# Moving the later index spreads from SyncE's queue to ScalarE's, one transfer per unit, in a cross-attention and table-FFN kernel

## The chip, the cores and the metric

The kernel runs on one core of one Trainium2 chip. The metric is device time in microseconds (us) of one execution; 300.24 us is the median of three runs of the kernel before.

## What is computed

The input is x (4 x 256 tokens of 256 features, so 1024 rows) and a context of the same size. Two residual blocks follow each other:

```
x = x + tanh(g_xattn) * xattn(layernorm(x), ctx)
x = x + tanh(g_ffn)   * ffn(layernorm(x))

xattn: q = x Wq + bq; k, v = ctx Wkv + bkv; 16 heads of 16 features; every query sees all 1024 keys
       q, k rounded to 127 steps per row and head, v to 127 steps per feature
       p = softmax(q k^T / 4), rounded to 255 steps of its row maximum; out = (p v) Wp + bp
ffn:   w = lut[idx] for gate, up (688 x 256) and down (256 x 688); lut has 16 entries
       out = (silu(x gate^T) * (x up^T)) down^T
```

So the weights of the FFN don't come as numbers but as three matrices of indices (0 to 15) into a table of 16 entries, and the kernel has to decode them.

## The kernel before

The 1024 rows are eight tiles t of 128 queries. A **unit** u = 16 t + h is one head h of one tile; there are 128 units, and every engine's program is a loop over them. In a unit TensorE makes the scores (128 queries by 1024 keys, line 1004), VectorE finds the row maximum (line 818), ScalarE takes the exponential and leaves it as 16-bit numbers in SBUF (line 632), SyncE's queue transposes a **pair** of units by DMA (line 339), and TensorE multiplies with v (line 1030), six units behind the scores (LAG = 6). All order is written out by hand with semaphores.

Up to unit 43 there are two banks of scores, so VectorE can be at most two units ahead of ScalarE. Up to there the exponentials of a pair lie in one of three buffers, named `work` in the trace, and their transposes in one of three more, named `work`, `ctxT_sb` and `zq_both` in turn (NPAIR = 3). ScalarE may not overwrite a buffer before its transpose has landed: the exponential of unit 2p waits for the transpose of pair p-3 (`probsT_landed` in `exp_unit`), and TensorE's product with v waits for its own pair's.

Beside this, units 1 to 41 decode the FFN's weights in 30 **pieces** (PIECE_AT): VectorE compares the indices with two numbers per partition and marks hits (line 809, `marks<-spread,group_sb`), TensorE multiplies the marks with the table's entries (line 1093), ScalarE copies the result out of PSUM (line 641, `parts`), and GpSimd adds three parts. The marks need the indices of a piece on all 128 partitions, eight copies of each row of 16. This copying is the **spread**: matrix m of the indices is cast to 16 bits by ScalarE, written to DRAM (`keep_indices`, line 352, semaphore `kept[m]`), and read back into `spread[m % 2]` with each row repeated (`spread_indices`, line 362). A matrix is spread in two or three column parts (CHUNKS), and each part takes three transfers (SPREAD_PARTS): one to 64 partitions and two to 32. The marks of a piece wait until all three transfers of its part have landed (`in_spread[m][c]`).

Before the change all 21 transfers of the seven parts are issued by SyncE. The first two parts of matrix 0 go out before the loop, its third part after the transposes of v, and the four others at units 5, 11, 17 and 24 (SPREADS), the three transfers of a part one behind the other. The transposes of pairs and of queries (`qT`, line 331) go through the same queue, in order.

Of the kernel before, what the change touches and what calls it, by code (L numbers as in the profile page):

```python
# [6 lines left out]
def gated_cross_attention_and_lut_ffn(  # L7
# [40 lines left out]
    VG = P // IR  # L48
# [12 lines left out]
    PIECES = [(m, a, min(PG, GS - a), P) for m in range(2) for a in range(0, GS, PG)] + \  # L61
# [1 line left out]
    NP = len(PIECES)  # L63

    CHUNKS = ((0, 2 * PG * C, 5 * PG * C, IC), (0, 4 * PG * C, IC), (0, IC // 2, IC))
    SPREADS = {5: (1, 0), 11: (1, 1), 17: (2, 0), 24: (2, 1)}

    PIECE_AT = {1 + 4 * i // 3: i for i in range(NP)}
    PARTS = PG * CC * IR
# [11 lines left out]
    with ExitStack() as ctx:  # L81
# [21 lines left out]
        spread = [sb(f"spread{i}", [P, IC], bf16) for i in range(2)]  # L103
# [108 lines left out]
        s = {n: sem(n) for n in names}  # L212
# [4 lines left out]
        kept = [sem(f"kept{m}") for m in range(MATS)]  # L217
        in_spread = [[sem(f"in_spread{m}_{c}") for c in range(len(CHUNKS[m]) - 1)] for m in range(MATS)]

        idx_dram = nc.dram_tensor("idx_dram", [MATS, IR, IC], bf16, kind="Internal").ap()  # L220
# [60 lines left out]
        def decode_bank(i):  # L281
# [4 lines left out]
        SPREAD_PARTS = ((slice(0, IR), slice(0, VG // 2), P // 4),  # L286
                        (slice(0, IR // 2), slice(VG // 2, VG), 0),
                        (slice(IR // 2, IR), slice(VG // 2, VG), 3 * P // 4))
        KEEPS = {1: 1, 4: 2}

        def key_bank(b):
            return (A[:, :], B[:, :], S[2][:, 0:2 * C], S[2][:, 2 * C:4 * C])[b]

# [9 lines left out]
        @block.sync  # L303
        def _(sp):
            sp.dma_start(ctxT_sb[:, 0, :], ctxT[0:P, :]).then_inc(in_ctx, 16)
            sp.dma_start(ctxT_sb[:, 1, :], ctxT[P:C, :]).then_inc(in_ctx, 16)
            sp.dma_start(x_sb[:, 0, :], x[0:P, :]).then_inc(s["in_x0"], 16)
            sp.dma_start(idx_sb[0], idx[0, :, :]).then_inc(in_idx[0], 16)
            for rows, groups, first in SPREAD_PARTS:
                sp.dma_start(entry[first:first + 4 * (rows.stop - rows.start), :], lut[groups, :].unsqueeze(0).broadcast_to(  # L310
                    [rows.stop - rows.start, VG // 2, VP])).then_inc(s["in_entry"], 16)
            sp.dma_start(group_sb[:, :], group).then_inc(s["in_entry"], 16)

            def transpose_keys(b):
                if b < 2:
                    sp.wait_ge(s["kparts_ready"], b + 1)
                else:
                    sp.wait_ge(s["klo_ready"], b + 1)
                sp.dma_start_transpose(keysT[:, :, b * P:(b + 1) * P].bitcast(u16),
                                       work[:, 2 * b:2 * b + 2, :].rearrange("p a n -> p (a n)")).then_inc(s["kT_landed"], 16)  # L320

            def transpose_v(m):
                sp.wait_ge(s["vint_ready"], V_ORDER.index(m) + 1)
                sp.dma_start_transpose(vint[:, :, m * P:(m + 1) * P].bitcast(u16),
                                       vTint[:, m, :].bitcast(u16)).then_inc(s["vint_landed"], 16)

            def transpose_q(n):
                sp.wait_ge(s["qparts_ready"], n + 1)
                if n >= 2:
                    sp.wait_ge(s["scores_ready"], (n - 1) * H)  # L330
                sp.dma_start_transpose(qT[n % 2][:, :, :].bitcast(u16),
                                       qparts[:, :, :, :, :].rearrange("p h r e d -> p (h r e d)").bitcast(u16)).then_inc(qT_landed[n % 2], 16)

            def transpose_probs(p):
                sp.wait_ge(s["probs_ready"], 2 * p + 2)
                i, before = pair_buffer(p), pair_before(p)
                if before is not None:
                    sp.wait_ge(s["pv_ready"], 2 * (before + 1))
                sp.dma_start_transpose(probsT[i].rearrange("p j b n -> p (j b) n"),
                                       probs[i].rearrange("p j n -> p (j n)")).then_inc(probsT_landed[i], 16)  # L340

            def transpose_last(u):
                p, j = divmod(u, 2)
                i = pair_buffer(p)
                sp.wait_ge(s["probs_ready"], u + 1)
                if j == 0:
                    sp.wait_ge(s["pv_ready"], 2 * (pair_before(p) + 1))
                sp.dma_start_transpose(probsT[i][:, j, :, :], probs[i][:, j, :]).then_inc(s["last_landed"] if j else probsT_landed[i], 16)  # L348

            def keep_indices(m):  # L350
                sp.wait_ge(s["idx16_ready"], m + 1)
                sp.dma_start(idx_dram[m, :, :].rearrange("a b -> (a b)").rearrange("(p n) -> p n", p=P),
                             idx16[:, m, :]).then_inc(kept[m], 16)

            def spread_indices(m, c):
                sp.wait_ge(kept[m], 16)
                if m >= 2:
                    sp.wait_ge(s["hot_ready"], len([q for q in PIECES if q[0] <= m - 2]))
                cols = slice(CHUNKS[m][c], CHUNKS[m][c + 1])
                for rows, groups, first in SPREAD_PARTS:  # L360
                    n = rows.stop - rows.start
                    sp.dma_start(spread[m % 2][first:first + 4 * n, cols], idx_dram[m, rows, cols].unsqueeze(1).broadcast_to(
                        [n, VG // 2, cols.stop - cols.start])).then_inc(in_spread[m][c], 16)

            def store(t):
                sp.wait_ge(s["res_ready"], t + 1)
                sp.dma_start(out[t * P:(t + 1) * P, :], x_sb[:, t, :]).then_inc(s["stored"], 16)

            keep_indices(0)
            spread_indices(0, 0)  # L370
            for b in range(KB):
                transpose_keys(b)
            transpose_q(0)
            for m in range(1, MATS):
                sp.dma_start(idx_sb[m], idx[m, :, :]).then_inc(in_idx[m], 16)
            spread_indices(0, 1)
            for m in V_ORDER:
                transpose_v(m)
            spread_indices(0, 2)
            for u in range(NU):  # L380
                t, h = divmod(u, H)
                if u >= NU - 2:
                    transpose_last(u)
                elif u % 2:
                    transpose_probs(u // 2)
                if u in KEEPS:
                    keep_indices(KEEPS[u])
                if u in SPREADS:
                    spread_indices(*SPREADS[u])
                n = queries_at(u - 8)  # L390
                if n is not None:
                    transpose_q(n)
                if t >= 3 and h == STORE:
                    store(t - 3)
            for t in range(NT - 3, NT):
                store(t)
            sp.wait_ge(s["stored"], 16 * NT)
# [164 lines left out]
        def _(act):  # L562
# [87 lines left out]
            def store_yT(p):  # L650
                act.wait_ge(s["yT_ready"], p + 1)
                if p:
                    act.wait_ge(s["gate_up_ready"], FG * p)
                nc.scalar.copy(yT[:, :, :].rearrange("p a b -> p (a b)"), AT).then_inc(s["yT_stored"], 1)  # L654
# [15 lines left out]
            def beside(u):  # L670
                t, h = divmod(u, H)
                if u - 2 in PIECE_AT:
                    store_parts(PIECE_AT[u - 2])
                if u in X_UNITS:
                    store_xnT(X_UNITS[u])
                if u + 1 in X_UNITS and u:
                    norm_x(range(*x_group(X_UNITS[u + 1])))
                if u in TO_16_BITS:
                    indices_to_16_bits(TO_16_BITS[u])
                n = queries_at(u - 1)  # L680
                if n is not None:
                    store_qz(n)
                if t >= 2 and h == YTR:
                    store_yT(t - 2)
                for g in range(FG):
                    if t >= 2 and h == GST[g]:
                        store_gate_up(t - 2, g, B[:, :])
                if t and h == OST:
                    store_oT(t - 1)

            act.wait_ge(s["shift_ready"], 2)
            norm_x(range(*x_group(1)))
            for u in range(NU):
                exp_unit(u)
                beside(u)
            store_yT(NT - 2)
            store_gate_up(NT - 2, 0, S[0][:, 0:2 * GU_W])
            store_oT(NT - 1)
# [527 lines left out]
```

## Time and profile before

| what | value |
|---|---|
| median of three runs | 300.24 us (299.19 to 301.02) |
| profiled execution | 301.16 us, its span 299.4 us |
| busy share of the span | PE 81%, DVE 81%, ACT 69%, POOL 52% |
| DMA | 56.79 MB; queue q1 (SyncE's) 54.24 MB, queue q10 (ScalarE's) 2.10 MB |

The span has three stages: until about 39 us the keys, values and first queries are made; from there to about 147 us attention units and decoding run together; from 147 to about 270 us attention and the FFN of finished tiles run together, and the last 30 us finish the last tiles. The change touches units 0 to 27, which lie between 39 us and 110 us.

PE is TensorE, DVE VectorE, ACT ScalarE, POOL GpSimd; SPq and ACTq are the DMA issues of SyncE and ScalarE. An arrow `<-` after an idle time names what ended the wait.

### The profile page before, as it was taken

The page shows a single profiled execution, that of the slowest core. Times are in us where ns is not written, and L with a number is a line of the kernel's source. Part 1 is how long each engine was busy: PE and PEld are TensorE (multiplying, and loading weights), DVE is VectorE, ACT ScalarE, POOL GpSimd, SP SyncE. Part 2 cuts the span into 40 slices and gives each one's busy share as a digit, 9 for nine tenths or more (in the row PEclk, how much of TensorE's full clock was granted, in tenths as well). Part 3 has the DMA queues.
Part 4 walks back from the last instruction along what each step waited for, and adds up shares of the span by engine and source line. Part 5 has one row for each costly group of instructions (what it writes and reads, how often), then busy time and mean ns, then how long its engine had stood idle before and what let it go on. Part 6 is the DMA issues. An engine that isn't in the chain of part 4 may idle for free. (4 is left out here: it accounts for less than half of the span.)

```text
span 299.4 us, 7199 instructions
## 1 busy us (share of the span) xinstructions
PE 243.3 (81%) x2672; PEld 170.1 (57%) x2672; DVE 241.8 (81%) x501; ACT 206.5 (69%) x386; POOL 154.7 (52%) x287
## 2 busy tenths in 40 slices
PE   6996068773947577997999999899999989998986
PEld 5752033542524344675567657666667656677874
DVE  4798997993698868998899899899899899873232
ACT  0534088592648574868979979979988988966222
POOL 1576454761286234976676457447447533533320
PEclk9999555557566557599999999999999999999799
DMA  7659999999999999999689999999997999997001
GB/s 260 200 177 191 216 315 222 231 219 195 255 157 244 200 230 207 190 136 190 118 181 228 200 204 195 205 207 212 217 222 164 178 242 192 191 198 155 8 0 36
DMA packets 166710, 56.79 MB, mean 190 GB/s; under 512 B 161554, under 2 KB 164756, under 8 KB 166036
## 3 DMA queue, kind: packets, MB, share of 16 engines
q1 hardware_dynamic: 164096, 54.24, 93.1%
q10 hardware_dynamic: 2580, 2.10, 2.1%
q8 instruction: 21, 0.34, 0.4%
q14 instruction: 13, 0.11, 0.1%
HBM read 13.85 MB, written 2.11 MB: 53 GB/s over the span
## 5 line engine op out<-in xcount | busy, mean ns | idle before, releaser
L818 DVE TENSOR_SCALAR_CACHE_REDUCE ctxT_sb<-S 128x1024 f16<-128x1024 f32 x128 | 153.0, 1219 | 25.1 <-PE S L1004 24.4
L632 ACT ACTIVATE work<-S,ebias 128x1024 uint16<-128x1024 f32 x86 | 95.7, 1114 | 38.9 <-DVE ctxT_sb L818 20.5
L1004 PE MATMUL S<-keysT,qT 64*128 64x512 f16 x256 | 56.4, 439 | 24.2 <-ACT work L632 14.0
L632 ACT ACTIVATE spread<-S,ebias 128x1024 uint16<-128x1024 f32 x42 | 46.5, 1111 | 3.7 <-DVE ctxT_sb L818 3.6
L1004 PEld LDWEIGHTS S<-keysT,qT 64*128 64x128 f16 x256 | 12.5, 95 | 44.0 <-ACT work L632 20.4
L506 POOL TENSOR_TENSOR vT<-vT 128x256 f32<-128x256 f32 x21 | 15.3, 729 | 41.5 <-ACT vT L666 41.5
L482 POOL TENSOR_TENSOR parts<-parts 128x160 f32<-128x160 f32 (+3 forms) x30 | 16.5, 551 | 38.6 <-ACT parts L641 38.6
L809 DVE TENSOR_SCALAR marks<-spread,group_sb 128x1280 bf16<-128x1280 bf16 (+3 forms) x60 | 34.2, 612 | 2.0 <-PE S L1093 1.1
L1062 PE MATMUL B<-yT,wg 128*128 128x128 f32 x144 | 25.8, 302 | 1.2 <-ACT vT L666 0.6
L1093 PE MATMUL S<-pickers,marks 128*128 128x48 bf16 (+1 forms) x536 | 24.7, 207 | 0.0
L1093 PEld LDWEIGHTS S<-pickers,marks 128*128 128x128 bf16 (+1 forms) x536 | 22.2, 113 | 3.6 <-issue 3.1
L1062 PEld LDWEIGHTS B<-yT,wg 128*128 128x128 f32 x144 | 19.2, 194 | 6.0 <-ACT yT L654 2.4
L1062 PE MATMUL B<-yT,wu 128*128 128x128 f32 x144 | 22.4, 279 | 0.0
L1030 PE MATMUL A<-vint,work 128*128 128x16 f16 x240 | 10.7, 172 | 13.5 <-DMA work<-work 9.1
L1030 PEld LDWEIGHTS A<-vint,work 128*128 128x128 f16 x240 | 8.3, 99 | 20.7 <-issue 10.7
L1062 PEld LDWEIGHTS B<-yT,wu 128*128 128x128 f32 x144 | 19.4, 196 | 0.0
L1074 PE MATMUL B<-wd,vT 128*128 128x256 f32 x72 | 18.5, 393 | 0.0
L493 POOL TENSOR_SCALAR nt<-rs,half 128x1 f32<-128x1 f32 x21 | 7.6, 363 | 19.8 <-DVE rs L847 18.4
L1030 PEld LDWEIGHTS A<-vint,spread 128*128 128x128 f16 x336 | 11.8, 96 | 9.4 <-issue 7.8
L632 ACT ACTIVATION_READ_ACCUMULATOR work<-S,ebias 128x1 f32 x86 | 17.1, 199 | 0.0
L510 POOL TENSOR_TENSOR vT<-vT 128x256 f32<-128x256 f32 x21 | 15.4, 732 | 1.7
L1030 PE MATMUL A<-vint,spread 128*128 128x16 f16 x336 | 14.8, 170 | 1.6 <-DMA spread<-spread 0.8
(157 smaller groups left out, 455.0 us busy)
## 6 DMA issues: line engine op xcount, KB each, us to landing
spread<-idx_dram SPq DMA_DIRECT2D x2, 688.0 KB
spread<-idx_dram SPq DMA_DIRECT2D x4, 344.0 KB
idx_dram<-idx SPq DMA_DIRECT2D x3, 344.0 KB, 4.5
ctxT_sb<-ctxT SPq DMA_DIRECT2D x2, 512.0 KB, 3.8
out<-x_sb SPq DMA_DIRECT2D x8, 128.0 KB, 2.3
spread<-idx_dram SPq DMA_DIRECT2D x3, 320.0 KB
x_sb<-x ACTq DMA_DIRECT2D x1, 896.0 KB, 13.1
spread<-idx_dram SPq DMA_DIRECT2D x1, 736.0 KB
```

Source lines behind the costliest of these rows:

```text
L482: pool.tensor_tensor(part(0), part(0), part(1), ALU.add).then_inc(s["sum_step"], 1)
L493: pool.tensor_scalar(nt1[:, :], a[:, :], a[:, 0:1], half2[:, 0:1], ALU.mult, ALU.mult).then_inc(s["newton_step"], 1)
L506: pool.tensor_tensor(gu[:, 1, :], gu[:, 0, :], gu[:, 1, :], ALU.mult).then_inc(s["gated_ready"], 1)
L510: pool.tensor_tensor(h, h, gu[:, 1, :], ALU.mult).then_inc(s["h_ready"], 1)
L632: nc.scalar.activation(probs[pair_buffer(p)][:, j, :], score_buffer(u)[:, :], ACT.Exp, bias=ebias[u % 3][:, :], scale=-1.0, accum_out=psum ...
L809: last = nc.vector.tensor_scalar(target, source, group_sb[:, v:v + 1], None, ALU.is_equal)
L818: nc.vector.tensor_scalar(junk[:, u % 2, :], score_buffer(u)[:, :], math.log(PMAX), None, ALU.add, ALU.min, accum_out=ebias[u % 3][:, :]). ...
L1004: last = nc.tensor.matmul(score_buffer(u)[:, c * HALF:(c + 1) * HALF], qT[t % 2][c * R:(c + 1) * R, h, :], keysT[c * R:(c + 1) * R, h, :], ...
L1030: last = nc.tensor.matmul(O[:, h * D:(h + 1) * D], probsT[pair_buffer(p)][:, j, i, :].bitcast(fp16), vint[:, i, h * D:(h + 1) * D], start= ...
L1062: last = nc.tensor.matmul(bank[:, half + j * P:half + (j + 1) * P], w[:, k, c * P:(c + 1) * P], yT[:, k, :], start=(k == 0), stop=(k == CC ...
L1074: last = nc.tensor.matmul(down_bank(p), h[:, c * P:(c + 1) * P], wd[:, c, :], start=(c == 0), stop=(c == FCH - 1))
L1093: last = nc.tensor.matmul(target, hot[i % HOTS][v][:, first:first + rows], pickers[:, v, :, :], start=(v == 0), stop=(v == VP - 1))
```

## The change

The third part of matrix 0 and both parts of matrices 1 and 2, fifteen transfers in all, are taken out of SyncE's program and put into ScalarE's, so they go through ScalarE's DMA queue. ScalarE issues one transfer of a part at the end of each of three successive units. The units move a little as well: the parts start at units 1, 6, 11, 17 and 25. The waits that stood ahead of the transfers (`kept[m]`, and for matrix 2 that matrix 0's marks are made) move with them to ScalarE and are made ahead of each transfer. The sources, destinations, sizes and semaphores of the transfers are as before.

```
-    SPREADS = {5: (1, 0), 11: (1, 1), 17: (2, 0), 24: (2, 1)}
+    SPREADS = {1: (0, 2), 6: (1, 0), 11: (1, 1), 17: (2, 0), 25: (2, 1)}
...
+        def spread_part(m, c, rows, first):
+            cols, n = slice(CHUNKS[m][c], CHUNKS[m][c + 1]), rows.stop - rows.start
+            return (spread[m % 2][first:first + 4 * n, cols],
+                    idx_dram[m, rows, cols].unsqueeze(1).broadcast_to([n, VG // 2, cols.stop - cols.start]))
...
# SyncE
             def spread_indices(m, c):
                 sp.wait_ge(kept[m], 16)
-                if m >= 2:
-                    sp.wait_ge(s["hot_ready"], len([q for q in PIECES if q[0] <= m - 2]))
...
-            spread_indices(0, 2)
             for u in range(NU):
...
-                if u in SPREADS:
-                    spread_indices(*SPREADS[u])
...
# ScalarE
+            def spread_indices(m, c, i):
+                rows, groups, first = SPREAD_PARTS[i]
+                act.wait_ge(kept[m], 16)
+                if m >= 2:
+                    act.wait_ge(s["hot_ready"], len([q for q in PIECES if q[0] <= m - 2]))
+                act.dma_start(*spread_part(m, c, rows, first)).then_inc(in_spread[m][c], 16)
...
             for u in range(NU):
                 exp_unit(u)
                 beside(u)
+                for i in range(len(SPREAD_PARTS)):
+                    if u - i in SPREADS:
+                        spread_indices(*SPREADS[u - i], i)
```

On SyncE, around the first part of matrix 1 (5120 columns), the queue held before, from the third pair of units on:

```order
L339 DMA_TRANSPOSE zq_both<-work 128x16x128
L362 DMA spread<-idx_dram 64x1x5120
L362 DMA spread<-idx_dram 32x1x5120 x2
L339 DMA_TRANSPOSE work<-work 128x16x128
L339 DMA_TRANSPOSE ctxT_sb<-work 128x16x128
L331 DMA_TRANSPOSE qT<-qparts 128x16x128
L339 DMA_TRANSPOSE zq_both<-work 128x16x128
```

Here the transpose of the fourth pair (`work<-work`) and all later ones stood behind the three transfers.

On SyncE now, at the same place (line numbers are six higher):

```order
L345 DMA_TRANSPOSE zq_both<-work 128x16x128
L345 DMA_TRANSPOSE work<-work 128x16x128
L345 DMA_TRANSPOSE ctxT_sb<-work 128x16x128
L337 DMA_TRANSPOSE qT<-qparts 128x16x128
L345 DMA_TRANSPOSE zq_both<-work 128x16x128
```

The transposes follow each other with nothing between them.

On ScalarE, the same stretch of units 6 to 8 before (exponential, then what stands beside it):

```order
L632 ACTIVATE work,psum_of_exp<-S,ebias 128x1024
L588 COPY xnT<-B 128x512
L632 ACTIVATE work,psum_of_exp<-S,ebias 128x1024
L641 COPY parts<-S 128x480
L632 ACTIVATE work,psum_of_exp<-S,ebias 128x1024
L641 COPY parts<-S 128x480
```

And units 6 to 8 on ScalarE now:

```order
L630 ACTIVATE work,psum_of_exp<-S,ebias 128x1024
L586 COPY xnT<-B 128x512
L694 DMA spread<-idx_dram 64x1x5120
L630 ACTIVATE work,psum_of_exp<-S,ebias 128x1024
L639 COPY parts<-S 128x480
L694 DMA spread<-idx_dram 32x1x5120
L630 ACTIVATE work,psum_of_exp<-S,ebias 128x1024
L639 COPY parts<-S 128x480
L694 DMA spread<-idx_dram 32x1x5120
```

Each unit's exponential and copy are followed by one of the three transfers, ahead of the next unit's exponential.

## Rows read from the trace of the kernel before

**Rows 1.** Windows of the stretch of the spreads; the second line names the columns.
```profile
core 0: us, PE busy (x) PEld busy (x) DVE busy (x) ACT busy (x) POOL busy (x), PEclk, DMA share, GB/s
39.00:69.00 30.00, 21.27 (x251) 13.42 (x251) 27.43 (x48) 23.06 (x41) 17.05 (x29) 0.53 1.09 235
69.00:77.00 8.00, 4.00 (x29) 2.23 (x29) 1.11 (x4) 3.89 (x8) 1.80 (x4) 0.61 1.19 215
77.00:91.00 14.00, 8.24 (x142) 5.51 (x140) 13.85 (x25) 7.56 (x15) 7.66 (x14) 0.62 1.18 207
91.00:103.00 12.00, 8.95 (x146) 5.75 (x146) 10.71 (x20) 7.70 (x14) 5.92 (x10) 0.64 1.07 211
103.00:115.00 12.00, 8.36 (x102) 5.70 (x103) 7.71 (x17) 8.04 (x16) 3.65 (x9) 0.50 1.20 228
```

**Rows 2.** Groups of instructions by line, ScalarE, 39 to 115 us: its exponentials.
```profile
line engine op names shapes xcount | busy us, mean ns | idle before us <-releasers
L632 ACT ACTIVATE work<-S,ebias 128x1024 uint16<-128x1024 f32 x30 | 33.6, 1119 | 25.7 <-DMA work<-work 12.5 <-DVE ctxT_sb L818 10.2 <-DMA ctxT_sb<-work 3.0
```

**Rows 3.** VectorE's waits, 69 to 115 us: total us, times, longest us.
```profile
DVE ctxT_sb L818 <- PE S L1004: 11.9, 5, 6.5
DVE marks L809 <- DMA spread<-idx_dram: 0.4, 1, 0.4
```

**Rows 4.** Timeline of SyncE's queue, 60 to 78 us.
```profile
start us, us, engine line op out<-in xcount [idle before <-releaser]
60.86 2.05 SPq L362 DMA_DIRECT2D spread<-idx_dram  x3
63.03 6.39 SPq L339 DMA_TRANSPOSE work<-work  x1
69.52 3.02 SPq L339 DMA_TRANSPOSE ctxT_sb<-work  x1
...
74.47 2.55 SPq L339 DMA_TRANSPOSE zq_both<-work  x1
```

**Rows 5.** Timeline of ScalarE, 66 to 74 us: the exponential of unit 12.
```profile
73.04 1.11 ACT L632 ACTIVATE work<-S,ebias 128x1024 uint16<-128x1024 f32 x1 [5.78 <-DMA work<-work]
```

**Rows 6.** Timeline of VectorE, 69 to 78 us: first marks of matrix 1, maximum of unit 14.
```profile
69.53 1.01 DVE L809 TENSOR_SCALAR marks<-spread,group_sb 128x1280 bf16<-128x1280 bf16 x2 [0.44 <-DMA spread<-idx_dram]
77.08 1.23 DVE L818 TENSOR_SCALAR_CACHE_REDUCE ctxT_sb<-S 128x1024 f16<-128x1024 f32 x1 [6.53 <-PE S L1004]
```

**Rows 7.** DMA issues, 61 to 68 us, last figure us from issue to landing.
```profile
work<-work SPq DMA_TRANSPOSE x1, 9.9
```

**Rows 8.** DMA, 68 to 77 us: rate in 40 slices, and issues with us to landing.
```profile
GB/s 91 276 82 151 92 53 258 289 290 291 289 286 232 207 184 64 0 6 9 9 63 288 291 288 289 291 275 284 286 283 283 283 289 263 224 265 247 205 226 210
...
ctxT_sb<-work SPq DMA_TRANSPOSE x1, 5.0
...
zq_both<-work SPq DMA_TRANSPOSE x1, 4.4
```

**Rows 9.** Transposes of `work`, 40 to 150 us: issue ns min/median/max; landing.
```profile
L339 SPq DMA_TRANSPOSE work<-work x8: 1318/5575/6928, 47.3 to 147.4; - x8
L339 SPq DMA_TRANSPOSE ctxT_sb<-work x7: 1849/2551/3133, 53.3 to 139.0; - x7
...
DMA to landing us min/median/max: 4.2/5.3/10.5
```

**Rows 10.** Line 362, all spreads: issue ns min/median/max.
```profile
L362 SPq DMA_DIRECT2D spread<-idx_dram x21: 600/655/1287, 19.5 to 109.9; - x21
```

**Rows 11.** Timeline of ScalarE's queue, 0 to 7.5 us: shortest and longest issue.
```profile
1.38 0.23 ACTq L564 DMA_DIRECT2D vT<-bq  x1
...
5.03 0.89 ACTq L571 DMA_DIRECT2D bp_sb<-bp  x1
```

**Rows 12.** Waits of SyncE's queue, 38 to 120 us: total us, times, longest us.
```profile
SPq L339 <- ACT work L632: 33.4, 12, 6.8
```

**Rows 13.** Transposes in and out of `spread`, 147 to 270 us: landing.
```profile
DMA to landing us min/median/max: 3.7/4.6/5.9
```

More of the change, by code:

```diff
@@ L356, in spread_indices @@
                 sp.wait_ge(kept[m], 16)
-                if m >= 2:
-                    sp.wait_ge(s["hot_ready"], len([q for q in PIECES if q[0] <= m - 2]))
-                cols = slice(CHUNKS[m][c], CHUNKS[m][c + 1])
                 for rows, groups, first in SPREAD_PARTS:
-                    n = rows.stop - rows.start
-                    sp.dma_start(spread[m % 2][first:first + 4 * n, cols], idx_dram[m, rows, cols].unsqueeze(1).broadcast_to(
-                        [n, VG // 2, cols.stop - cols.start])).then_inc(in_spread[m][c], 16)
+                    sp.dma_start(*spread_part(m, c, rows, first)).then_inc(in_spread[m][c], 16)
             def store(t):
```

## The prediction, made before the run

> **What bounds the kernel now.** I read the page's slices first to find the stage that the change touches, then the windows of that stage, then who waits for whom there, and last the timelines of the engines in one of its stalls.
>
> The fifteen moved transfers lie between 39 and 115 us (units 0 to 29). In this stretch of 76 us no engine is full [rows 1]: adding the five windows, DVE is busy 27.43 + 1.11 + 13.85 + 10.71 + 7.71 = 60.8 us, ACT 23.06 + 3.89 + 7.56 + 7.70 + 8.04 = 50.3 us, PE 50.8 us at a granted clock of 0.50 to 0.64. The reader is to see that DVE is nearly full where nothing stalls (27.43 of 30, 13.85 of 14) and almost idle in one window (1.11 of 8). So the stage is VectorE's, interrupted by stalls.
>
> The stalls come through ScalarE. Before its 30 exponentials of the stretch it idles 25.7 us, of which 12.5 + 3.0 = 15.5 us end with the landing of a transpose and 10.2 us with VectorE's maximum [rows 2]. The first kind is a buffer that isn't free. VectorE, which may be two units ahead, feels only what outlasts its lead: from 69 us on, five waits of 11.9 us in all for new scores [rows 3], and next to nothing before.
>
> The largest stall shows the chain. SyncE issues a part of matrix 1 at 60.86 us and then the transpose of pair 3, whose issue alone takes 6.39 us [rows 4] and which lands after 9.9 us [rows 7]; the next ones need 5.0 and 4.4 us [rows 8]. ScalarE wants the buffer of pair 3 at 67.3 us for unit 12, gets it after 5.78 us [rows 5], and VectorE loses 6.53 us before the maximum of unit 14 [rows 6]. Over the stage the transposes into `work`, whose turn mostly comes just behind a part, take 5.58 us to issue in the median, those into `ctxT_sb` 2.55 us [rows 9]. After the stage, with no spreads about, a transpose lands in 4.6 us, at most 5.9 [rows 13]. So a part costs the transpose behind it some 5 us (9.9 less 4.6 to 5.0).
>
> **The change part by part.**
>
> *SyncE loses fifteen issues*, 15 x 0.655 = 9.8 us [rows 10]. By itself I price that at nothing: the queue still waits 33.4 us for exponentials in the stage [rows 12]. What counts is that the transposes no longer stand behind a part's data.
>
> *The stall that goes.* Ceiling: the 11.9 us of VectorE's five waits [rows 3]. The floor of the gain is below nothing only through ScalarE (below); of the waits themselves it is zero, if the transposes are as late as now. What is late next are the DMA engines. The stretch moves 30 x 235 + 8 x 215 + 14 x 207 + 12 x 211 + 12 x 228 GB/s, which is 16.9 MB [rows 1]; at 289 GB/s, the best that stands for several slices [rows 8], that takes 58.6 us. In 76 us this is a load of 77%, in 64 us (all waits gone) 92%. At such a load some transposes still come late, so I take two thirds of the ceiling, 7.9 us.
>
> *ScalarE gains fifteen issues.* The same transfer costs SyncE 0.600 to 1.287 us, median 0.655 [rows 10]; ScalarE's own issues at the start cost 0.23 to 0.89 us [rows 11]. No row shows one of them beside running exponentials. The lower end is nothing on the path, if the issue lies beside the instruction still running; the upper end from these rows is 15 x 1.287 = 19.3 us of ScalarE's time. I take the median, 9.8 us, as it is the same transfer. It stands ahead of the next exponential, and behind that stand the copy of `parts` and the scores two units on. ScalarE's total becomes 50.3 + 9.8 = 60.1 us in a stretch of some 70, so most is covered by its waits for VectorE (10.2 us now). Units that also carry a cast, a normalisation or a copy have no such cover, and I put a quarter, 2.5 us, on the path.
>
> *The added waits.* `kept[1]` at unit 6 is the only one that can bind: SyncE now writes matrix 1 out earlier too, since the first pair's transpose no longer stands behind a part. Nothing is put down for it; it is in the third rival.
>
> *The spreads land at other times.* A part's last transfer goes out two units after its first. The first marks of matrix 1 waited 0.44 us for their part [rows 6], which was then issued at 60.86 us; now its last transfer goes out at unit 8, about there or a little before. I price that at nothing, covered by the five units to the marks.
>
> *Sum.* 7.9 - 2.5 = 5.4 us off. On the profiled execution (301.16 us, 299.4 us of it span) that gives 295.8; the three timed runs have their median 0.92 us lower, so 300.24 - 5.4 = 294.8, rounded to 295.0. The stages after unit 44 only start earlier.
>
> Which of two rules holds decides the 7.9 us. Rows 4 and 7 show a transpose waiting behind data of its own queue. The Trainium skill ("DMA: Bandwidth & Descriptors", section "Queues, rings and completion order") says that each DMA engine takes turns between the queues that have work for it, a packet at a time. By that the transposes get a share of each engine while a part is under way, as the forecast has it.
>
> **The rivals.**
>
> *A, the forecast* (0.58): gain 5.4 us, with its own range from the full ceiling less a quarter of the short issues to a third of the ceiling less half the issues: about 290 to 298.5.
>
> *A', more than that* (0.04): the stage gets denser and TensorE's clock, 0.50 to 0.64 there, is granted higher; scores and project steps then shorten as well, below 290. Against it: PE is busy 50.8 of 76 us and is not what VectorE mostly waits for.
>
> *B, the engines are the limit, not the queue* (0.15): the same 16.9 MB pass the same engines, and a transpose that was behind a part is now beside it and lands as late. Then ScalarE's 15.5 us of waits stay, its issues fall into these very waits and cost nothing, SyncE's 9.8 us are saved where it waits anyhow, and the time is 300.2, within 299 and 301.5. For it: a DMA share above 1 in every window [rows 1]. Against it: the rate falls to 82 and 53 GB/s while the part drains and stands at 289 when transposes run alone [rows 8], so there is room beside a part. The Trainium skill has this rule too, on the same page under "Issuing engines are not separate DMA queues": issuing from several engines saves only the sequencer's time to issue, usually small. No run here shows yet which of the two outweighs.
>
> *C, ScalarE is held at the issue* (0.17): slower. SyncE is inside the issue of a transpose for 2.55 us of every pair in the median, up to 6.93 [rows 9]. If ScalarE's issue has to wait for that, the price is per issue, on the engine that frees the score banks. The point from which it decides: ScalarE has 76 - 50.3 = 25.7 us left in the stretch, over 15 issues 1.7 us each; above it the stage gets longer than now even with every transpose on time. At 2.0 us each the stage is 4.3 us longer, 304.5; at 2.55 us it is 12.5 us, 312.7. Against it: issues behind a pending transpose on SyncE itself take 0.60 to 1.29 us [rows 10].
>
> *D, a part comes too late* (0.06): the change does what it says, but a part split over three units, beside transposes that take turns with it, or a wait on `kept[1]` that stops ScalarE at unit 6, makes VectorE wait at the first marks of a part. At 1 to 2 us for each of four parts that eats the 5.4 us: 299 to 303.
>
> **How the numbers follow.** What a measurement can tell from no change is about 0.5%, 1.5 us: 298.7 to 301.7. A and A' lie below it: 0.62. B lies in it but for 0.02 above; C gives 0.02 to it (issues near 1.7 us) and 0.15 above; D half each: same 0.13 + 0.02 + 0.03 = 0.18, slower 0.02 + 0.15 + 0.03 = 0.20. The range goes from 290 to 304: it leaves out A' and a little of A below, and the larger part of C above, some 0.17 in all. A's own range stands above.
>
> **What would show it.** Right: ScalarE's waits for transposes between unit 0 and 29 fall from 15.5 to under 6 us, and VectorE's 11.9 to about 4; the longest landing of a transpose of `work` falls from 10.5 to about 7 us and the median of its issue from 5.58 to 3 us or less; ScalarE's fifteen issues take 0.5 to 0.9 us each; unit 44 starts some 5 us earlier and everything after it keeps its length. B would show landings as long as now with the transposes issued earlier; C issues of 2 us and more on ScalarE, and VectorE waiting for scores in units that carry one; D waits of the marks for `spread`. The prediction is wrong if the 11.9 us stay, or if ScalarE's issues don't fit beside its exponentials.

## The result, and the profile after

The changed kernel takes 327.75 us (median of six runs) against 299.87 us for the kernel before on the same chip: 1.073 times as long, interval 1.067 to 1.080. Its runs lie between 319.76 and 340.10 us where those of the kernel before lie within 2 us; the ratio rests on the two lowest, 319.76 and 323.55. The profile is of the 319.76 us run, span 318.0 us, 18.6 us more than before.

17.6 us of these are lost in the stage that the change touches. Unit 44's exponential, the first into `spread`, starts at 147.27 us before and at 164.83 us now:

```profile
147.27 1.10 ACT L632 ACTIVATE spread<-S,ebias 128x1024 uint16<-128x1024 f32 x1
```

```profile
164.83 1.10 ACT L630 ACTIVATE spread<-S,ebias 128x1024 uint16<-128x1024 f32 x1
```

VectorE's waits in this stage (total us, times, longest us), first before, 38 to 147 us, then after, 38 to 165 us:

```profile
DVE ctxT_sb L818 <- PE S L1004: 16.7, 10, 6.5
DVE marks L809 <- PE S L1093: 1.1, 2, 0.6
DVE marks L809 <- issue: 0.5, 1, 0.5
...
```

```profile
DVE ctxT_sb L826 <- PE S L1012: 27.0, 13, 7.6
DVE marks L817 <- PE S L1101: 6.7, 2, 6.4
DVE marks L817 <- DMA spread<-idx_dram: 2.8, 1, 2.8
DVE marks L817 <- issue: 0.3, 1, 0.3
```

With the 0.4 us of [rows 3] the first sum is 18.7 us, the second 36.8: 18.1 us more, which accounts for the loss. VectorE's work is the same; it stands still longer: 10.3 us more for scores, 5.6 for TensorE's products with the marks, 2.4 for a late part. Behind it stand the transposes again, by two paths. The first is the known one. ScalarE's waits for them in the stage after:

```profile
ACT work L630 <- DMA zq_both<-work: 19.3, 3, 6.5
...
ACT work L630 <- DMA work<-work: 6.6, 2, 6.2
ACT work L630 <- DMA ctxT_sb<-work: 1.4, 2, 1.0
```

That is 27.3 us, where before (38 to 147 us) it was 15.1 + 3.0 = 18.1. The three waits for `zq_both` are new. The second path is TensorE, which waits 17.1 us for `zq_both` and 8.3 us for `qT`, the queries of the next tile, where before it waited 10.3 us for transposes in all. VectorE's longest wait, 7.64 us, came by this path alone (timeline, 80 to 95 us):

```profile
92.07 0.61 PE L1012 MATMUL S<-keysT,qT 64*128 64x512 f16 x2 [8.30 <-DMA qT<-qparts]
92.72 1.23 DVE L826 TENSOR_SCALAR_CACHE_REDUCE ctxT_sb<-S 128x1024 f16<-128x1024 f32 x1 [7.64 <-PE S L1012]
```

The second part of matrix 1 shows this collision. ScalarE issues its transfers at 75.25, 77.35 and 79.50 us (timeline of ScalarE):

```profile
74.92 1.12 ACT L630 ACTIVATE work<-S,ebias 128x1024 uint16<-128x1024 f32 x1
75.25 0.61 ACTq L694 DMA_DIRECT2D spread<-idx_dram  x1
...
76.02 0.56 ACT L639 COPY parts<-S 128x480 f32<-128x480 f32 x1
```

The issue begins and ends while the exponential runs, and the next copy follows without a gap: it costs ScalarE nothing. All fifteen begin while an instruction of ScalarE runs, and behind one alone is there a gap, 1.41 us, which ends with VectorE's maximum (issue ns min/median/max):

```profile
L694 ACTq DMA_DIRECT2D spread<-idx_dram x15: 597/660/727, 41.5 to 122.6; - x15
```

On SyncE's queue meanwhile a transpose is held at its issue for 12.96 us (timeline, the counterpart of [rows 4], whose longest was 6.39):

```profile
75.11 3.51 SPq L337 DMA_TRANSPOSE qT<-qparts  x1
78.71 12.96 SPq L345 DMA_TRANSPOSE zq_both<-work  x1
91.77 2.01 SPq L345 DMA_TRANSPOSE work<-work  x1
```

And the DMA view of 78 to 92 us (the rate in 40 slices of 0.35 us, queues, and issues with us to landing) answers [rows 7, 8]:

```profile
GB/s 9 10 223 550 50 37 36 38 186 399 354 168 144 110 223 13 34 45 15 105 522 106 71 72 3 29 73 39 5 304 285 300 5 281 288 280 7 279 102 259
...
q10 hardware_dynamic: 160, 1.51, 44.3%
...
qT<-qparts SPq DMA_TRANSPOSE x1, 16.8
zq_both<-work SPq DMA_TRANSPOSE x1, 15.0
work<-work SPq DMA_TRANSPOSE x1, 5.6
```

The reader is to see the many slices below 75 GB/s up to about 88 us, while both queues have work. By the sizes of the packets, the 279 to 304 GB/s between 88 and 91 us are the part's last rows, eight at a time, beside which transposes get 1 to 31 GB/s; they reach 259 to 292 GB/s from 91.6 us on, when the part is through. Transposes beside the part land after 16.8 and 15.0 us, the next one after 5.6. Before, the longest landing of the stage was 10.5 us [rows 9].

### The profile page after: what moved, and what is told of

It reads as the page before. It is cut to its first block and busy times, and to the rows that moved or that the text cites. A ratio compares the mean times of both kernels' runs of the same rounds, so it can differ in the third digit from the quotient of the medians.

```text
span 318.0 us, 7203 instructions
## 1 busy us (share of the span) xinstructions
PE 244.2 (77%) x2672; PEld 170.4 (54%) x2672; DVE 241.6 (76%) x501; ACT 206.5 (65%) x386; POOL 154.5 (49%) x287
## 5 line engine op out<-in xcount | busy, mean ns | idle before, releaser
L1012 PE MATMUL S<-keysT,qT 64*128 64x512 f16 x256 | 57.2, 445 | 32.1 <-DMA qT<-qparts 17.6
L504 POOL TENSOR_TENSOR vT<-vT 128x256 f32<-128x256 f32 x21 | 15.3, 727 | 42.0 <-ACT vT L664 42.0
L1038 PE MATMUL A<-vint,zq_both 128*128 128x16 f16 x224 | 10.1, 172 | 21.0 <-DMA zq_both<-work 19.0
L1038 PEld LDWEIGHTS A<-vint,zq_both 128*128 128x128 f16 x224 | 7.7, 98 | 28.0 <-DMA zq_both<-work 20.6
L1038 PEld LDWEIGHTS A<-vint,work 128*128 128x128 f16 x240 | 8.3, 99 | 14.9 <-issue 10.5
## 6 DMA issues: line engine op xcount, KB each, us to landing
x_sb<-x ACTq DMA_DIRECT2D x1, 896.0 KB, 12.4
```

Of the source, the lines that this page charges most:

```text
L504: pool.tensor_tensor(gu[:, 1, :], gu[:, 0, :], gu[:, 1, :], ALU.mult).then_inc(s["gated_ready"], 1)
L1012: last = nc.tensor.matmul(score_buffer(u)[:, c * HALF:(c + 1) * HALF], qT[t % 2][c * R:(c + 1) * R, h, :], keysT[c * R:(c + 1) * R, h, :], ...
L1038: last = nc.tensor.matmul(O[:, h * D:(h + 1) * D], probsT[pair_buffer(p)][:, j, i, :].bitcast(fp16), vint[:, i, h * D:(h + 1) * D], start= ...
```

## The experiments

Two theories stood at the start: that two queues in flight together are the cost (a part on ScalarE's queue runs beside the transposes instead of ahead of them), and that the three stalls made of one are. The new places of the parts were a third.

**e1: three transfers together, still on ScalarE's queue**

```
-                for i in range(len(SPREAD_PARTS)):
-                    if u - i in SPREADS:
-                        spread_indices(*SPREADS[u - i], i)
+                if u in SPREADS:
+                    for i in range(len(SPREAD_PARTS)):
+                        spread_indices(*SPREADS[u], i)
```

> ScalarE's queue as in the changed kernel, at the same units, but all three transfers of a part at the end of one unit. Theory Q (two queues in flight: while a row copy of ScalarE's queue is in flight, SyncE's transposes hardly move, and the copies slow as well): still slower than before, 310 to 330 us, transposes issued beside a part land after 10 us or more. Rival S (the split over three units makes three stalls of one): the time comes back to 297 to 302 us.

Measured: 314.38 us (310.06 to 325.41) against 300.01. Still slow without the split, and at 310.06 us with a granted clock of 0.855, where the kernel before has 0.852, so a lower clock of TensorE isn't needed for it. Transposes of `work` and its neighbours land after up to 16.9 us:

```profile
DMA to landing us min/median/max: 4.2/4.8/16.9
```

**e2: SyncE's queue, one transfer per unit, at the new units**

```
# SyncE's loop, behind the transpose of the unit; ScalarE issues none
# spread_one: the new spread_indices of ScalarE, issued by SyncE
...
+                for i in range(len(SPREAD_PARTS)):
+                    if u - i in SPREADS:
+                        spread_one(*SPREADS[u - i], i)
...
```

> SyncE's queue, but one transfer of a part per unit, at the units of the changed kernel. Theory Q: one queue only, so 295 to 303 us, no transpose landing later than about 10 us. Rival S: the split is what costs, so 315 us or more, as the changed kernel.

Measured: 300.47 us, ratio 1.003 (1.000 to 1.007), longest landing 9.2 us. The split by itself is no cost. It even shortens ScalarE's waits for transposes to 9.8 us, but the parts now come later, and VectorE waits 5.2, 6.1 and 1.2 us at three marks for them (the view puts the 6.1 down to `issue`; the part's last row ends 0.4 us before these marks), so nothing is won.

**e3: SyncE's queue, together, at the new units**

```
...
+                if u in SPREADS:
+                    for i in range(len(SPREAD_PARTS)):
+                        spread_one(*SPREADS[u], i)
...
```

> SyncE's queue, three transfers together as before, only the units are those of the changed kernel (1, 6, 11, 17, 25). Theory Q and rival S: both 298 to 302 us. Rival P (the new places cost, the third part of matrix 0 at unit 1 above all): 310 us or more.

Measured: 301.61 us, ratio 1.003 (1.000 to 1.007). The places are not it. It differs from e1 only in the engine that issues the parts, and with it in the queue: 301.61 against 314.38 us.

**e9: one part alone on ScalarE's queue**

```
+    SPREADS = {5: (1, 0), 17: (2, 0), 24: (2, 1)}   # SyncE, as before
+    MOVED = {11: (1, 1)}                            # ScalarE, one transfer per unit
...
```

> The kernel before, with one of the five parts alone (the second of matrix 1) on ScalarE's queue, one transfer each at units 11, 12 and 13; the four others as before. Theory Q (each part beside transposes costs by itself): a fifth of the change's 28 us, 303 to 309 us. Rival K (the collisions only add up where one runs into the next): 298 to 302 us.

Measured: 309.28 us, ratio 1.028 (1.023 to 1.034). One part of five costs 9 us, a third of the whole and at the upper edge of what theory Q expected. Its first transfer runs into the transpose that stands behind the part before it; the timeline of SyncE and the landings between 68 and 86 us:

```profile
63.86 6.12 SPq L346 DMA_TRANSPOSE work<-work  x1
70.08 13.56 SPq L346 DMA_TRANSPOSE ctxT_sb<-work  x1
83.69 1.76 SPq L338 DMA_TRANSPOSE qT<-qparts  x1
```

```profile
work<-work SPq DMA_TRANSPOSE x1, 20.2
ctxT_sb<-work SPq DMA_TRANSPOSE x1, 15.5
```

VectorE has one wait of 16.9 us there. So the cost depends on what a part meets, which fits the wide spread of the changed kernel's runs. In e1 the last two parts take 6.6 us each beside transposes, no longer than the 7.2 and 7.3 of e3.

**e4, e4b: keeping the two apart by waits**

```
# e4: SyncE, ahead of the transpose of an odd unit; the third part of matrix 0 at unit 3
+                    for v in (u - 1, u):
+                        if v in SPREADS:
+                            m, c = SPREADS[v]
+                            sp.wait_ge(in_spread[m][c], 16 * len(SPREAD_PARTS))
...
# e4b: besides, ScalarE ahead of a part (and likewise for the transposes of v and of queries)
+                    act.wait_ge(probsT_landed[pair_buffer(p)], 16 * (pair_turn(p) + 1))
...
```

> ScalarE's queue, three transfers together, the third part of matrix 0 at unit 3; SyncE's next transpose waits until the part has landed, so that hardly any transpose is in flight beside a part. Theory Q: the cost of the change goes although the queue is ScalarE's, 298 to 306 us, and a part lands in 6 to 8 us again. Rival A (ScalarE's issuing or its queue is slow by itself): 315 us or more.

> As e4_act_alone, but ScalarE too waits, ahead of each part, until the transposes issued so far have landed, so that no transpose is in flight beside a later part. Theory Q: no collision is left (e4 had one at matrix 1's first part, a landing of 16 us), each part lands in 5 to 7 us and no transpose takes over 7 us to land; what stays are the waits themselves, 300 to 308 us. Rival A (ScalarE's queue is slow by itself): 312 us or more.

Measured: 312.89 us (ratio 1.040, 1.034 to 1.045) and 319.10 us (1.063, 1.058 to 1.067). Both missed the time of theory Q, and 319.10 us lies where rival A was expected. In e4 one collision was left, a `zq_both` transpose held 14.36 us at its issue; the median landing was 4.4 us. In e4b no transpose took longer than 6.3 us to land:

```profile
DMA to landing us min/median/max: 4.3/4.9/6.3
```

The collisions are gone, on the same queue of ScalarE, and the five parts take 5.9 to 7.6 us there, so that queue isn't slow by itself and rival A falls in spite of the time. But four of the five parts now cost ScalarE a stop until the transposes are through, and then the transposes stop until the part is (ScalarE's waits; `issue` is the wait ahead of its own transfers, and their issue):

```profile
ACT work L635 <- issue: 26.6, 4, 10.1
```

SyncE's queue of the kernel before gets the same order without such a stop of ScalarE: the next transpose is merely behind the part.

**e6 and its variants: one engine kept busy, away from all spreads**

```
+                if 60 <= u < 120 and u % 4 == 0:
+                    act.dma_start(other[0:17, :], ctxT[0:17, :]).then_inc(in_other, 16)
...
```

> The kernel before, with 15 plain copies of 17 rows of 4 KB (nothing reads them) put on ScalarE's queue in units 60 to 116, every fourth unit, where no spread is about. 17 rows don't divide over the 16 DMA engines, so one engine should carry them, some 2.6 us each at 0.15 us a row. Theory L (a transpose moves on all engines in step): while such a copy is in flight the whole DMA rate falls towards nothing, and transposes land in 8 us or more against 4.6; the time rises by 5 to 40 us. Rival W (only the share of that engine is lost): the rate stays above half, landings rise by no more than the copy's 2.6 us, time up by 0 to 5 us.

> As e6_one_engine with 16 rows of 4 KB, one row on each of the 16 engines, so 0.15 us each. Both theories: within 2 us of the kernel before, landings as before.

> The kernel before with the same 15 copies of 17 rows of 4 KB as in e6_one_engine, every fourth unit, but on SyncE's queue, behind the transpose of a pair. Theory L+T (the transposes move in step, and besides the two queues take turns on the busy engine): the copies cost a good part of their 2.6 us each here too, since the next transpose cannot run past the busy engine, 315 to 335 us. Theory Q alone (harm only between two queues): 300 to 306 us.

> e6_one_engine once more, for an interval beside e6c_one_engine_sp on the same chip: 330 to 340 us.

Measured: 336.62 and again 337.08 us (ratio 1.126, 1.114 to 1.138) with 17 rows, 305.80 us (one run) with 16 rows, and 343.18 us (1.142, 1.129 to 1.155) with 17 rows on SyncE's queue. Fifteen copies of 68 KB cost 37.6 us, 2.5 us each, on ScalarE's queue and 43.7 us, 2.9 each, on SyncE's, more than expected there. With 16 rows a copy costs about 0.5 us; that is 6.9 us in all where at most 2 were expected. In the packets the 17 rows follow one another, 0.155 us apart, as on one engine, while the 16 rows overlap. The DMA view of 170 to 178 us, 17 rows on ScalarE's queue (slices of 0.2 us):

```profile
GB/s 166 212 283 282 291 288 283 280 283 255 231 226 191 197 157 41 20 41 20 20 41 20 20 20 41 20 20 5 91 274 291 292 291 289 289 267 233 257 120 9
...
other<-ctxT ACTq DMA_DIRECT2D x2, 68.0 KB
spread<-spread SPq DMA_TRANSPOSE x3, 8.5
```

From the 16th slice on the rate is 5 to 41 GB/s for thirteen slices, 2.6 us, and the copy itself is 68 KB in that time, 26 GB/s. So the transposes stand almost still on all engines while a single one is busy; if only that one's share were lost, an estimated 270 GB/s (15/16 of 289) would be left. The same copies on SyncE's queue cost no less, so theory Q alone, harm only between two queues, falls: a copy that keeps one engine busy holds the transposes whichever queue it is in. One rival was not tried, that any copy in flight holds them, however many engines it uses: no copy here is as long on all engines at once.

**e5: half rows**

```
...
+                for cols in (slice(0, half), slice(half, 2 * half)):
+                    act.dma_start(to[:, cols], source[:, :, cols]).then_inc(in_spread[m][c], 16)
```

> The changed kernel with every transfer of ScalarE's queue cut into two of half the columns, so rows of 4.6 to 5.9 KB instead of 9.2 to 11.8 KB and 30 issues. Theory T (an engine that has both queues' work does one row of the copy for each few packets of the transpose, and the transpose waits for the engine that is furthest behind): twice as many turns for the same bytes, so the collisions shorten, 308 to 320 us. Rival C (each transfer that is issued beside a transpose costs, whatever its size): 330 us or more.

Measured: 314.65 us (309.89 to 321.33), longest landing 15.9 us. Twice as many transfers are not twice the cost, so the rival falls. The ratio is 1.037 (1.030 to 1.045), below the changed kernel's 1.073, and the time lies where theory T put it, but the chip is another; and e1 came to 314.38 us with whole rows. How much of it is the length of the rows, and how much what each part happens to meet, stays open.

**e7, e8, e10: what there was to gain, and two tries at it**

```
# e7: data of the five parts left out     # e8: one transfer to 128 partitions
+  cols = ... slice(8192 + 128 * c, ...)  +  SPREAD_PARTS = ((slice(0, IR), slice(0, VG), 0),)
...
# e10: SyncE's queue, one transfer per unit, earlier
+    SPREADS = {4: (1, 0), 9: (1, 1), 15: (2, 0), 22: (2, 1)}
```

> The kernel before, with the data of the five later parts left out (each transfer 128 columns instead of 4608 to 5888; the marks are made from the first part's indices, so the FFN's weights are not the reference's). It is the floor for any change to these transfers. The prediction's ceiling of 11.9 us puts it at 286 to 290 us; if the waits for transposes have another cause, 297 us or more.

> The kernel before (SyncE's queue, its units), with each part as one transfer to all 128 partitions, eight copies of a row side by side, so that each of the 16 engines carries 8 rows, where before eight of them carried 12 and the others 4. Theory: a part blocks the queue for about two thirds of its 7 us, so 294 to 298 us. Rival: rows read eight times from DRAM or the three shorter issues mattered, 300 us or more.

> One queue (SyncE's), the four later parts one transfer per unit but earlier, from units 4, 9, 15 and 22, and the third part of matrix 0 ahead of the loop as before. e2_sp_split lost 12.5 us in VectorE's waits for late parts at 61.9, 91.3 and 105.9 us and gained shorter landings. Theory: with the parts in time the gain stays, 292 to 297 us, against the floor of 291 us with the data left out. Rival: the queue has no room and the waits only move, 299 to 302 us.

Measured: with the data away 291.12 us (ratio 0.975, 0.970 to 0.980), between the two expectations. So a handling that still moves the data can hardly give more than some 7.5 us. Transposes land in 6.4 us at most, and VectorE still waits 9.7 us for scores (38 to 165 us):

```profile
DVE ctxT_sb L819 <- PE S L1005: 9.7, 10, 2.9
```

One transfer per part takes 303.42 us (ratio 1.015, 1.011 to 1.020). The theory that a part's uneven share of rows is the limit was wrong: the part takes 6.9 us as before, and the transpose behind the part is out of its issue at the same time as before, 61.37 + 7.86 = 69.23 us against 63.03 + 6.39 = 69.42 us [rows 4]:

```profile
60.66 0.59 SPq L359 DMA_DIRECT2D spread<-idx_dram  x1
61.37 7.86 SPq L336 DMA_TRANSPOSE work<-work  x1
```

The earlier split takes 302.98 us (1.006, 1.003 to 1.009), just above the range of its rival: VectorE no longer waits for parts but 19.6 us for scores. Neither beats the kernel before; why e8 is 4.5 us slower was not tried.

## Why the prediction was wrong

*What bounds the stage* held in the main: VectorE's waits, behind waits for transposes, behind the parts. But the path isn't ScalarE's alone; the largest wait after the change, 7.6 us, came through TensorE and the queries.

*The ceiling* of 11.9 us was too large: with the data gone the kernel gains 7.5 us, and VectorE still waits 9.7 us for scores in the stage, of 16.7. The 7.9 us put down for the stall were already more than there was.

*The stall that goes* is the step that failed, and with the sign. I took it that a transpose which doesn't stand behind a part in its queue is free of it, but for the DMA engines' load of 77% to 92%. It is beside the part instead, and lands later than behind it: 15 to 17 us against 9.9; in place of a gain of 7.9 us VectorE lost 18.1. I reckoned with the engines' bytes per second as if a transpose could use whatever engine is idle. The copies on one engine show that it can't: while one engine was busy, no transposes to speak of moved on the other fifteen. That all sixteen have to be free for it to move is the reading that fits. Whether a part runs ahead of a transpose (the queue's own order) or together with it then decides how long both take. From the packets of the traces, the time from the first to the last row of the second part of matrix 1, and the packets of transposes that started in it (one transpose is 2048):

```
before (SyncE, together)         7.5 us    459 packets
changed (ScalarE, split)        12.4 us   1557
e1 (ScalarE, together)          12.8 us   2289
e2 (SyncE, split)                9.9 us   2352
e3 (SyncE, together)             7.4 us    429
e4b (ScalarE, waits both ways)   6.5 us      0
e5 (ScalarE, split, half rows)  12.4 us   3017
```

Ahead of the transposes on SyncE's queue, or alone on ScalarE's, this part takes 6.5 to 7.5 us, and a transpose alone an estimated 1.8 us (2048 packets of 256 bytes at 289 GB/s). In one queue, both split, the part and a transpose's worth of packets take 9.9 us (e2); in two queues 12.4 us pass with fewer packets. That two queues take turns on the busy engines, a row here and a few packets there, fits this, and so do the half rows, beside which nearly twice as many packets start in the same 12.4 us; it is argued, as this is one part of one trace and the time of e5 didn't settle it.

I used the Trainium skill for the forecast ("DMA: Bandwidth & Descriptors", section "Queues, rings and completion order": an engine takes turns between its queues at packets). No run here shows the turns themselves. They may be as it says, but a share of each engine is worth little to a transfer that waits for all of them, and the measurement decides. The other rule of that page, under "Issuing engines are not separate DMA queues", which I gave to rival B, has only the time to issue saved; that nothing was gained agrees with it, and the 1.073 is a loss besides.

*ScalarE's issues*: I put 2.5 us on the path. They take 0.66 us as priced, but begin under a running exponential and cost nothing. Rival C, the one on the other side, had the right sign and the wrong cause; ScalarE's longest issue takes 0.73 us.

*The rivals* lacked the one that came: B had the transposes land as late as before, not later. D's waits for a late part occur once, 2.8 us.

One row spoke against me and I passed over it. In [rows 8] the rate falls not only to 82 and 53 GB/s at the part's end, which I read as room, but to 64, 0, 6, 9 and 9 GB/s near 72 us, with no part about and transposes issued. The same view lists a single instruction packet:

```profile
q8 instruction: 1, 0.02, 0.8%
```

A whole microsecond without transposes behind one foreign packet was the sign. The traces bear it out: they hold 117 such packets of 16 KB with a transpose in flight and no row of a copy near, and behind every one of them the transposes fall to 40 packets per us or less for 0.6 us, where some 1130 pass when they run freely; of 313 stretches without such a packet, taken at random under the same conditions, 30 fall as low. That the packet is the cause was not tested by itself.

## What to carry to other kernels

A DMA transpose and a bulk copy are best kept in one queue, one behind the other, where both would be in flight at the same time: on two queues nothing was gained here, and most of the time they drew each other out. Before moving a transfer to another queue, look in the trace for what the DMA rate does when anything else runs beside the transposes, not for the mean load. And what stands ahead in a queue can be cheaper than the same thing beside it.

## What the runs showed that I had not expected

One DMA engine that carries 17 rows of 4 KB for 2.6 us stops transposes on all sixteen: 5 to 41 GB/s against 289, and 2.5 us of kernel time per copy on ScalarE's queue, 2.9 on SyncE's. Sixteen rows, which overlap, cost about 0.5 us (one run). So here a copy of 17 rows is five times as dear as one with a row less.

The first part of matrix 1, 1.3 MB, took 6.9 us whether it went as three transfers to 64, 32 and 32 partitions or as one to 128 (e8). What limits it was not tried.

A DMA issue by ScalarE under a running exponential took 0.60 to 0.73 us and, fourteen times of fifteen, left no gap in its work; the one gap ended with VectorE's maximum.
